# Sending the experts' first rows from the gated norm, reordering the 16-head front, and constant products in gaps

## The edit

- In layer 2, the gated norm stores the first 12 chunks of the experts' rows as soon as they are copied, and fetches the rows of the first four experts for the first tile, before it ends. The experts' phase fetches from the fifth on; the rest of the rows is stored ahead of the ninth fetch and waited for ahead of the fifth tile. `SentRows` holds the buffers and the space outside that both phases use.
- In the 16-head front, the clear of `val_pair` comes last on GpSimd, the additions for both halves are one instruction, the scaling of the last queries follows the rounds, and the sums of the squared keys are made in the rounds, with one logarithm and one exponential behind them. The first three pairs of swapped inputs are fetched here.
- The exponential, sum, scaling and turning of `end` move to the start of the main part, where `end` later serves as the third `out` buffer.
- Constant products are added in the front, at the start of the main part, at the start of the two-sequence attention (`small_attention_phase`), in the first steps of layer 0's attention and behind its last, and in the gated norms' first steps and behind their last turns.

```diff
+                if sent:
+                    sp.wait_ge(copied.sem, copied.at(first_turn[1]))
+                    for g in range(HALVES):
+                        sp.dma_start(sent.outside[g, :, 0:early * CHUNK],
+                                     rows_t[D * g:D * g + EXPERTS, 0:early * CHUNK]).then_inc(early_stored.sem, 16)
+                    sp.wait_ge(early_stored.sem, early_stored.at(32))
+                    for e in range(sent.early):
+                        for g in range(HALVES):
+                            sp.dma_start(sent.row[e][D * g:D * g + D, :], sent.outside[g, e:e + 1, cols(0)].to_broadcast(
+                                [D, TILE])).then_inc(early_landed.sem, 16)
+                    sp.wait_ge(early_landed.sem, early_landed.at(32 * sent.early))
...
-                    if not center:
+                    if not center or s < 2:
                         keep_busy(2)
...
                     keep_busy(26)
                     turn(0)
                     turn(1)
+                    keep_busy(10)
...
+                pe.wait_ge(last_ready.sem, last_ready.at(1))
                 for j in range(PAIRS + 4):
                     if j < 3:
                         score(j)
+                    if j < 2:
+                        keep_busy(x_ps[:, 0:2 * P], 20)
...
+                        keep_busy(o_ps[:, 0:2 * P], 20)
...
+                    if n == 2:
+                        pe.wait_ge(l_turned.sem, l_turned.at(1))
+                    if n >= 2:
+                        keep_busy(3)
                     keys_values(n)
...
+                keep_busy(8)
...
-                pe.wait_ge(end_scaled.sem, end_scaled.at(1))
-                for p in two:
-                    for t in range(4):
-                        mm = pe.transpose(t_ps[p][:, t * P:(t + 1) * P], end[:, 4 * p + t, 0:P], tower.ident[:])
-                    mm.then_inc(t_made.sem, 1)
-                for p in two:
-                    for t in range(4):
-                        mm = pe.transpose(row_ps[p][0:1, t * P:(t + 1) * P], end[:, 4 * p + t, P:SEQ],
-                                          tower.ident[:])
-                mm.then_inc(t_made.sem, 1)
+                keep_busy(14)
+
+            @block.sync
+            def _(sp):
+                for j, buf in enumerate(swapped):
+                    for g in two:
+                        sp.dma_start(buf[half(g), :], src[half(1 - g), j * SEQ:j * SEQ + P]).then_inc(swapped_in.sem, 16)
+                sp.wait_ge(swapped_in.sem, swapped_in.at(16 * HALVES * len(swapped)))
 
             @block.gpsimd
             def _(pool):
                 pool.memset(end_row[:], 0.0).then_inc(cleared.sem, 1)
                 pool.memset(last_wide[:], 0.0).then_inc(cleared.sem, 1)
-                pool.memset(val_pair[:], 0.0)
...
-                        for g in two:
-                            ins = pool.tensor_tensor(a[:, g, :, x], a[:, g, :, x], k_cross[n % 2][:, g, :, y], ALU.add)
-                        ins.then_inc(k_added.sem, 1)
-                    if n == 2:
-                        pool.wait_ge(l_rooted.sem, l_rooted.at(1))
-                        pool.wait_ge(l_added.sem, l_added.at(4))
-                        l3 = last[:].rearrange("p (h d) -> p h d", d=D)
-                        pool.tensor_tensor(l3, l3, last_stat[:, :, None].to_broadcast([BATCHES, Q_HEADS + 1, D]),
-                                           ALU.mult).then_inc(l_normed.sem, 1)
-                pool.wait_ge(t_read.sem, t_read.at(1))
+                        pool.tensor_tensor(a[:, :, :, x], a[:, :, :, x], k_cross[n % 2][:, :, :, y],
+                                           ALU.add).then_inc(k_added.sem, 1)
+                pool.wait_ge(l_rooted.sem, l_rooted.at(1))
+                pool.wait_ge(l_added.sem, l_added.at(4))
+                l3 = last[:].rearrange("p (h d) -> p h d", d=D)
+                pool.tensor_tensor(l3, l3, last_stat[:, :, None].to_broadcast([BATCHES, Q_HEADS + 1, D]),
+                                   ALU.mult).then_inc(l_normed.sem, 1)
+                pool.wait_ge(last_read.sem, last_read.at(1))
                 pool.wait_ge(cleared.sem, cleared.at(2))
                 for slot in range(4):
                     ins = pool.tensor_copy(
                         last_wide[:].rearrange("p (a s) c -> p a s c", s=4)[:, :, slot, MS * slot:MS * slot + MS],
                         last_q_t[:].rearrange("p m (a s) -> p a s m", s=4)[:, :, slot, :])
                 ins.then_inc(widened.sem, 1)
-                pool.wait_ge(end_inverted.sem, end_inverted.at(1))
-                pool.tensor_tensor(end[:], end[:], end_stat[:, :, None].to_broadcast([P, 8, SEQ]),
-                                   ALU.mult).then_inc(end_scaled.sem, 1)
+                pool.memset(val_pair[:], 0.0)
...
-                for g in two:
-                    x = slice(PAIRS * g, PAIRS * g + PAIRS)
-                    act.wait_ge(k_summed.sem, k_summed.at(g + 1))
-                    act.activation(k_stat[:, x], k_stat[:, x], ACT.Ln, scale=1.0 / D, bias=eps).then_inc(k_logged.sem, 1)
-                    act.wait_ge(k_logged.sem, k_logged.at(g + 1))
-                    act.activation(k_stat[:, x], k_stat[:, x], ACT.Exp, scale=-0.5).then_inc(k_rooted.sem, 1)
+                act.wait_ge(k_summed.sem, k_summed.at(rounds))
+                act.activation(k_stat[:], k_stat[:], ACT.Ln, scale=1.0 / D, bias=eps).then_inc(k_logged.sem, 1)
+                act.wait_ge(k_logged.sem, k_logged.at(1))
+                act.activation(k_stat[:], k_stat[:], ACT.Exp, scale=-0.5).then_inc(k_rooted.sem, 1)
...
-                act.wait_ge(end_lowered.sem, end_lowered.at(1))
-                act.activation(end[:], end[:], ACT.Exp, scale=D ** -0.5).then_inc(end_exped.sem, 1)
-                done = 2 + BATCHES // 4
-                for p in two:
-                    act.wait_ge(t_made.sem, t_made.at(done + p + 1))
-                    act.activation(end_t[:, p, :], t_ps[p][:], ACT.Copy).then_inc(t_read.sem, 1)
-                act.wait_ge(t_made.sem, t_made.at(done + 3))
-                act.wait_ge(cleared.sem, cleared.at(1))
-                for p in two:
-                    ins = act.activation(end_row[32 * p:32 * p + 1, :], row_ps[p][0:1, :], ACT.Copy)
-                ins.then_inc(t_read.sem, 1)
...
-                for g in two:
-                    x = slice(PAIRS * g, PAIRS * g + PAIRS)
-                    dve.tensor_reduce(k_stat[:, x], k_square[:, x, :], AX, ALU.add).then_inc(k_summed.sem, 1)
+                    dve.tensor_reduce(k_stat[:].rearrange("p (g j) -> p g j", g=2)[:, :, n * per:(n + 1) * per],
+                                      in_round(k_square, n), AX, ALU.add).then_inc(k_summed.sem, 1)
...
-                ins.then_inc(end_lowered.sem, 1)
-                dve.wait_ge(end_exped.sem, end_exped.at(1))
-                dve.tensor_reduce(end_stat[:], end[:], AX, ALU.add).then_inc(end_summed.sem, 1)
-                dve.wait_ge(end_summed.sem, end_summed.at(1))
-                dve.reciprocal(end_stat[:], end_stat[:]).then_inc(end_inverted.sem, 1)
...
-        out = [ph.sb(f"out{r}", [P, MS, P]) for r in range(ring_o)]
+        out = [ph.sb(f"out{r}", [P, MS, P]) for r in range(ring_o - 1)] + [end[:, :, 0:P]]
...
+                def turn_end(p):
+                    to, made = start_round(("end_late", p))
+                    pe.wait_ge(end_weighted.sem, end_weighted.at(1))
+                    for t in range(4):
+                        mm = pe.transpose(to[:, t * P:(t + 1) * P], end[:, 4 * p + t, 0:P], tower.ident[:])
+                    mm.then_inc(made, 1)
+
+                def turn_end_last(p):
+                    to, made = start_round(("end_last", p))
+                    for t in range(4):
+                        mm = pe.transpose(to[0:1, t * P:(t + 1) * P], end[:, 4 * p + t, P:SEQ], tower.ident[:])
+                    mm.then_inc(made, 1)
+
+                def keep_busy(n):
+                    for _ in range(n):
+                        pe.matmul(o_ps[:], tower.ones[:], tower.banish[:, 0:4, :], start=True, stop=True)
...
-                for n in range(2):
-                    project(n)
+                project(0)
+                keep_busy(6)
+                turn_end(0)
+                turn_end(1)
+                project(1)
+                keep_busy(14)
                 turn_queries(0, 0)
                 turn_queries(0, 1)
                 project(2)
...
+                        turn_end_last(0)
+                        turn_end_last(1)
...
+                pool.wait_ge(end_inverted.sem, end_inverted.at(1))
+                pool.tensor_tensor(end[:], end[:], end_total[:, :, None].to_broadcast([P, 8, SEQ]),
+                                   ALU.mult).then_inc(end_weighted.sem, 1)
...
+                act.activation(end[:], end[:], ACT.Exp, scale=D ** -0.5).then_inc(end_exped.sem, 1)
                 for n in range(3):
                     squares(n)
+                    if n == 0:
```

(124 more changed lines are left out.)

24 lines of the change are left out of this document (12 added, 12 removed).

## The computation

```
# layer 2, the last stage of its feed-forward block
flat = _rmsnorm(x, ln2_w).reshape(-1, Cx)
probs = softmax(flat @ router_w.T)
tp, ti = top_k(probs, 2)
tp = tp / (sum(tp) + 1e-09)
weights = sum(tp[..., None] * one_hot(ti, NE), axis=1)
for e in range(NE):
    hh = silu(flat @ w1[e].T) * (flat @ w3[e].T)
    out = out + weights[:, e:e + 1] * (hh @ w2[e].T)

# layer 3, attention: 16 query heads, one key and value head
q, (k, v) = x @ wq.T, split(x @ wkv.T)
q = _rmsnorm(_rope(q), q_norm_w)
k = _rmsnorm(_rope(k), k_norm_w)
mask = (cols <= rows) & (rows - cols <= 128)
attn = softmax(where(mask, q @ k.T * scale, NEG))
out = attn @ v
return out @ wo.T
```

## Baseline

| | before |
|---|---|
| median of three runs | 3244.86 us |
| profiled execution: own time, its span | 3252.24 us, 3250.5 us |
| mean granted TensorE clock | 0.971 |
| busy: PE, DVE, ACT, POOL | 3002.5, 2143.0, 1735.6, 1173.4 us |
| stretch 2200 to 2220: PE, DVE, POOL busy; clock | 11.11, 11.17, 20.00 us; 0.83 |
| stretch 2220 to 2240 | 10.42, 17.80, 9.65 us; 0.66 |
| stretch 2240 to 2260 | 9.72, 8.02, 1.91 us; 0.78 |
| stretch 2260 to 2280 | 7.19, 6.54, 4.99 us; 0.59 |
| stretch 2280 to 2300 | 14.62, 17.01, 14.73 us; 0.87 |

### Its profile

The page is one execution under the profiler, slowest core; times in us unless marked ns, Lnnn a source line. Parts: engine busy times, 40 slices in busy tenths (PEclk is TensorE's granted clock), DMA queues, the critical chain, the costliest instruction groups (busy, mean ns, idle before and its releaser), DMA issues. The chain is left out here.

```text
span 3250.5 us, 60607 instructions
## 1 busy us (share of the span) xinstructions
PE 3002.5 (92%) x22321; PEld 1885.4 (58%) x22321; DVE 2143.0 (66%) x4185; ACT 1735.6 (53%) x3883; POOL 1173.4 (36%) x1167
## 2 busy tenths in 40 slices
PE   7999989999999999989889799995899999989999
PEld 6999867446565655467555533343566666664444
DVE  7999835106464654359679544445999999966777
ACT  1323334556657566656535433343666666655665
POOL 4666511001010101028267232224777777750000
PEclk9999988999999999999999999997999999999999
DMA  2000000000000000000000132210000000004686
GB/s 91 16 18 13 1 19 13 1 1 8 7 4 4 4 5 3 4 7 2 9 1 1 31 74 56 58 39 16 12 11 5 5 5 5 4 24 41 68 65 65
DMA packets 75644, 66.40 MB, mean 20 GB/s; under 512 B 20502, under 2 KB 70840, under 8 KB 74936
## 3 DMA queue, kind: packets, MB, share of 16 engines
q1 hardware_dynamic: 75352, 62.52, 11.6%
HBM read 55.58 MB, written 2.51 MB: 18 GB/s over the span
## 5 line engine op out<-in xcount | busy, mean ns | idle before, releaser
L729 ACT ACTIVATE p_hidden<-p_hid_ps,net_bias 128x344 f32<-128x344 f32 x816 | 381.7, 548 | 228.7 <-PE p_hid_ps L676 170.1
L702 PE MATMUL p_y_ps<-p_hidden,net_down 128*64 128x344 f32 x1632 | 287.1, 466 | 3.9 <-DVE p_hidden L778 3.9
L2810 DVE TENSOR_TENSOR p_hid<-p_silu,p_pair_ps 128x344 f32<-128x344 f32 x288 | 134.7, 510 | 173.6 <-PE p_pair_ps L2759 94.0
L676 PE MATMUL p_hid_ps<-xn,net_up 64*128 64x344 f32 x1248 | 239.8, 485 | 5.1 <-PEq L332 4.6
L778 DVE TENSOR_TENSOR p_hidden<-p_hidden,p_row 128x344 f32<-128x344 f32 x384 | 175.2, 514 | 81.2 <-ACT p_hidden L729 43.4
L2791 ACT ACTIVATE p_silu<-p_pair_ps 128x344 f32<-128x344 f32 x288 | 116.0, 455 | 202.0 <-PE p_pair_ps L2748 202.0
L1955 POOL TENSOR_TENSOR p_prob<-p_prob,p_total 128x1024 f32<-128x1024 f32 (+1 forms) x128 | 185.3, 1469 | 53.1 <-DVE p_total L2125 53.1
L1942 POOL TENSOR_TENSOR p_rot<-p_rot,p_cross 128x512 f32<-128x512 f32 x128 | 160.1, 1272 | 111.2 <-DVE p_cross L2099 111.2
L2495 POOL TENSOR_TENSOR p_qt<-p_qt,p_q_sum 97x512 f32<-97x512 f32 (+1 forms) x44 | 46.4, 1054 | 425.9 <-DVE p_q_sum L2438 425.9
L702 PEld LDWEIGHTS p_y_ps<-p_hidden,net_down 128*64 128x64 f32 x1632 | 103.3, 136 | 161.1 <-issue 45.8
L2737 POOL TENSOR_TENSOR p_weighted<-routed_hn,p_row 128x344 f32<-128x344 f32 x96 | 88.9, 947 | 251.7 <-PE p_pair_ps L2764 207.0
(11 more groups left out here) (477 smaller groups left out, 7972.9 us busy)
## 6 DMA issues: line engine op xcount, KB each, us to landing
p_row<-gated_rows SPq DMA_DIRECT2D x192, 86.0 KB, 2.9
p_row<-mark_rows SPq DMA_DIRECT2D x192, 86.0 KB, 10.3
tok_x<-in_tok_x SPq DMA_DIRECT2D x11, 384.0 KB, 5.4
out<-h SPq DMA_DIRECT2D x12, 172.0 KB, 4.1
shared_value_pairs<-shared_values SPq DMA_DIRECT2D x16, 128.0 KB, 2.5
p_swapped<-xn SPq DMA_DIRECT2D x64, 32.0 KB, 1.8
p_x<-in_tok_x SPq DMA_DIRECT2D x5, 384.0 KB
p_kinds<-in_tok_c3w SPq DMA_DIRECT2D x1, 1280.0 KB, 6.8
```

The source lines that it names most:

```text
L676: mm = pe.matmul(hid_ps[k % ring][:, 0:TILE], w_up[half(g), n, :], x[half(g), cols(t)], start=True, stop=not experts or by_rows)
L702: mm = pe.matmul(y_ps[u][half(g), 0:TILE], w_down[:, n, :], hid[k % hidden_ring][:], start=n == 0, stop=last and not experts)
L729: act.activation(hid[k % hidden_ring][:], hid_ps[k % ring][:, 0:TILE], func, bias=b_up[:, n:n + 1]).then_inc(act_done.sem, 1)
L2810: dve.tensor_tensor(hid[n % ring_h][g][:], silu[n % 2][g][:], c_of(n, g)[:, 0:TILE], ALU.mult).then_inc(hid_ready.sem, 1)
```

## Measured

The kernel now needs 0.96% less time.

The changed kernel takes 3211.87 us (median of 4 runs, 3208.58 to 3216.42) where the kernel before takes 3243.3 us (4 runs, 3239.89 to 3245.7): 31.4 us less, ratio 0.9904, 95% interval [0.9892, 0.9917], so 27 to 35 us. The profiled execution has a span of 3214.6 us and a mean granted clock of 0.983 (before 0.971).

The account below looks back on a forecast made before the run. No single engine bounds the kernel where the change acts, but chains of waits at phase starts or ends. Experts 8, front and main part 17.5, products 0.5 sum to 26 us: 3244.9 - 26 = 3219 us, range 3209 to 3229.

Parts of the forecast that it names:

- Experts, forecast 8 us: Start of layer 2's experts: GpSimd's first product 9.0 us earlier with rows in place, 1 us back for a longer norm.
- Keys' scaling 5 to 6 us earlier: 16-head front: clearing later, sums inside the rounds and merged additions start the keys' scaling 5 to 6 us earlier.
- End of the front, forecast 9.7 us: End of the 16-head front: the exponential and all behind it up to the phase's end leave, 9.7 us go.
- Main part, forecast 5.4 us won and 3 put back: 16-head main part's start: first projection's 5.4 us wait for swapped inputs goes; softmax, transposes and copies put back about 3.
- Constant products, forecast 0 to 2 us: Attention starts and norms' ends: products fill gaps, may raise the granted clock; gain and delay nearly cancel, 0 to 2 us.
- the forecast of 17 to 18 us: 16-head front and main part: net gain from earlier keys' scaling, the front's shorter end and the main part's earlier projection.

Follow-up runs that it names:

- run 10: Not a follow-up run: the words are from "TensorE had run 10 us at a mean granted clock of 0.73", a duration behind the experts' wait.

## Afterwards

### Why the prediction was right, and where its terms were off

The forecast was 3219 us (3209 to 3229), 26 us less than before; measured are 3211.87 us, 31.4 less. Direction and mechanism held, and the gain was larger than forecast. That the sum lies so near is partly luck: by the traces the experts' phase gave 3.4 us more than forecast, and the stretch of the front up to the end scores 3.8 us less, so two terms that were mis-sized nearly cancel.

The main cause of the gain is waits taken off phase boundaries, in two parts that add up: the experts no longer wait for their first rows, and the softmax of the last queries and the fetch of the swapped inputs no longer stand alone between the front and the main part. With the reordered 16-head front alone the kernel took 3224.54 us, 19.4 us less (0.9939); with the experts' rows sent early alone 3230.88 us, 10.8 us less (0.9964). Their product, 0.9903, is within the noise the ratio of the whole change, 0.9904. Within the front and the main part the shares below are read from the traces; no run makes one of these steps alone.

- **Experts, forecast 8 us: undersized.** The forecast took the wait of 9.0 us for the first rows as the gain, and took 1 us back for a longer norm. The phase got 11.4 us shorter. Behind the wait TensorE had run 10 us at a mean granted clock of 0.73, partly at 1.2 GHz (0.50 up to 1874.4 us of the trace) and partly at 2.4 GHz (1.00 from 1876.4), and did 50 matmuls instead of 66: by an estimate 2.4 us that a wait costs after it has ended. The forecast put this at nothing. In three kernels without the wait the clock was 1.00 through the phase's first 10 us and the phase took 308.99 to 309.00 us, one of them with no added product; in a fourth, the changed kernel with all added products left out, the clock fell to 0.50 for some 3 us although nothing was waited for, and the phase took 310.48. With the wait it took 320.36 to 320.72 in four kernels, so the gain is 9.9 to 11.7 us, of which the wait is 9.0. The norm kept its length (37.47 and 37.65 us), as the early fetches are issued 4 us before it ends; it took 38.50 us both in a kernel that sends early and in one that doesn't. The Trainium skill, "TensorE: Matmul & The Clock Gate", section "What's actually happening", says that the default state is throttled and that activity releases it; by that rule, the trace agrees, with 0.59 in the idle stretch, 0.73 in the next and 1.00 in the third.
- **Keys' scaling 5 to 6 us earlier: right for the reordering, not for what follows.** The forecast took the earlier start over as time won by the front. In the front alone the scaling starts 6.4 us earlier (23.95 against 30.34 us after the front's start), in the whole change 4.7 us, and 5.4 us with the added products of the front and the main part left out (24.91), though kernels with the same front differ by 0.9 us themselves (23.95 and 24.87). But the scaling itself went from 4.69 to 6.49 us, because GpSimd's scaling of the last queries (2.00 us) had been moved beside it: the first of its two instructions, which ran at the same time, took 4.08 us instead of 2.28, the second 2.49 as before. With GpSimd's scaling put back between the rounds, the keys' scaling took 4.70 us again. This contention was missing from the forecast. Up to the first reduction of the end scores the front alone gained 51.89 - 48.64 = 3.25 us, the whole change 1.66, against 5.5 forecast. The Trainium skill, "SBUF — State Buffer", section "Who interferes with whom", says that a VectorE instruction with two SBUF inputs contends with a GpSimd instruction that reads SBUF; both scalings read SBUF, and the 1.8 us bear it out.
- **End of the front, forecast 9.7 us: right.** From the end scores' first reduction to the next phase 12.42 us became 3.31, that is 9.1 us.
- **Main part, forecast 5.4 us won and 3 put back: right in kind, by 1.3 us too low.** The first projection starts with the phase, and the main part is 3.7 us shorter, 3.9 us without products: what the softmax, its transposes and its copies put back is some 1.7 us, the rest of 5.4 - 3.7, and not 3.
- **Constant products, forecast 0 to 2 us: right.** Taken out altogether they leave 3214.54 us (0.9912), 2.6 us from the whole change and within its uncertainty; taken out of the 16-head attention alone, 3211.76 us, no difference; added to layer 0 alone, 1.0003 [0.9994, 1.0012]. By the traces layer 2's first attention is 2.3 to 4.1 us shorter with them (218.17 and 217.34 us with them, 220.49 to 221.47 in six kernels without), and the front is 1.6 to 2.5 us longer (53.54 us against 51.01 to 51.96).

For front and main part together the forecast of 17 to 18 us stands against 16.7 us by the phases of the front alone and 14.4 by those of the whole change. With layer 2's first attention the phases whose difference the experiments repeat sum to 11.4 + 14.4 + 2.3 = 28.1 us, near the lower end of the measured 27 to 35 us. What the rest is stays open: phases that an edit doesn't touch differ from trace to trace by as much. The same 16-head front as before the change took 64.31, 64.48 and 65.73 us, and the part between layer 0's and layer 2's attentions 843.20 to 847.24 us in six kernels with the same instructions there.

### What to carry to other kernels

Ask at every phase boundary what the first instruction waits for, and whether that transfer or sum can be started in the phase before or moved beside the first work of the next; add to a removed wait the slow stretch that TensorE may run behind it (here 0.9 to 2.4 us). When work moves to GpSimd's free end, look at what VectorE runs there. A gain of one phase in one pair of traces is no gain until the timing, or a trace of a kernel without the edit, says so.

### What the runs showed of the hardware that was not expected

Layer 0's norm and attention, without any added product, took 99.03 and 99.05 us in two kernels and 92.89, 92.93 and 91.20 us in three others, whose instructions up to there are the same. TensorE was busy all of the 20 us in which they differ, from 40 us behind the phase's start: the granted clock was 0.59 there (251 and 252 matmuls) in the long ones, 0.93 (364 and 365) or 1.00 (395) in the short ones. The fall itself is in all five, with a clock of 0.81 to 0.83 in the 20 us before. In the kernel before the change it came at some 476 us, behind 6 us in which TensorE had been busy for 3.8; from 478 us on the engine was busy throughout, at first at 0.50. So what differs is how long the clock stayed low under the same work, and that could cost 6 us in one execution and little in the next. Why it came back sooner in some traces is open. With products added in this phase the clock was 1.00 in both stretches (92.60 to 92.75 us in three kernels), though the kernel's median didn't move.
